# When the second eight early weight panels are loaded in a fused two-layer block kernel

**Profiler page.** How to read it: one execution, slowest core, us unless ns; L and a number is a source line. 1 busy time by engine, 2 the same in 40 slices (tenths; PEclk the granted TensorE clock), 3 DMA queues, 4 the chain that set the end, 5 groups by cost and what they waited for, 6 DMA issues and landing times.

```text
span 496.5 us, 7951 instructions
## 1 busy us (share of the span) xinstructions
PE 460.9 (93%) x2754; PEld 289.2 (58%) x2754; DVE 346.6 (70%) x934; ACT 213.8 (43%) x444; POOL 151.4 (31%) x154
## 2 busy tenths in 40 slices
PE   8979978994689899999999999999999999999993
PEld 7868857994689544454644445464445465444453
DVE  4988955873488596977656995737798745677543
ACT  4679914662356796631345221137312134512120
POOL 1878674647573070201063120127020101000000
PEclk9999986999799999999999999999999999999997
DMA  8977532695564599031242131005033002023001
GB/s 285 367 273 251 162 96 77 197 302 180 155 202 132 170 311 297 28 102 29 62 128 64 44 84 44 0 1 167 24 84 86 0 1 84 13 59 100 23 1 50
DMA packets 34483, 58.83 MB, mean 118 GB/s; under 512 B 4545, under 2 KB 18369, under 8 KB 34370
## 3 DMA queue, kind: packets, MB, share of 16 engines
q1 hardware_dynamic: 29776, 47.12, 29.4%
q0 software_dynamic: 3840, 10.49, 7.4%
q10 hardware_dynamic: 818, 0.61, 0.4%
HBM read 47.85 MB, written 14.42 MB: 125 GB/s over the span
## 4 chain that ended last, share of the span: by engine, by line
PE 67%; DVE 12%; another core or an unknown queue 3%; issue 2%; ACT 2%; DMA 1%; POOLq 0%
PE bank L2088 18%; PE bank L2089 17%; PE bank L2058 6%; PE bank L2061 6%; PE bank L1665 4%; PE bank L1667 4%; PE bank L1666 3%; PE bank L2119 3%; PE bank L2120 3%; DVE peak L1366 2%; PE bank L1902 2%; DVE Bh L1358 2%; DVE stage L1307 2%; PE bank L1905 1%
## 5 line engine op out<-in xcount | busy, mean ns | idle before, releaser
L1639 ACT ACTIVATE sg<-bank,colv 128x512 f32<-128x512 f32 x64 | 44.0, 688 | 166.2 <-PE bank L2089 165.8
L2088 PE MATMUL bank<-Bh,Wh 128*128 128x512 f16 x256 | 97.1, 379 | 0.4 <-DVE Bl L1361 0.4
L2088 PE MATMUL bank<-Ah,Wh 128*128 128x512 f16 x256 | 97.1, 379 | 0.0
L2089 PE MATMUL bank<-Al,Wh 128*128 128x512 f16 x256 | 97.0, 379 | 0.0
L2089 PE MATMUL bank<-Bl,Wh 128*128 128x512 f16 x256 | 97.0, 379 | 0.0
L1358 DVE TENSOR_SCALAR_CACHE_REDUCE Ah<-sg 128x512 f16<-128x512 f32 x32 | 21.9, 684 | 45.2 <-ACT sg L1639 45.2
L2088 PEld LDWEIGHTS bank<-Ah,Wh 128*128 128x128 f16 x256 | 25.0, 98 | 32.0 <-DVE Al L1342 1.8
L1665 PE MATMUL bank<-EL,turned 128*128 (+1 forms) x133 | 42.5, 320 | 0.7 <-ACT yb L1570 0.6
L2088 PEld LDWEIGHTS bank<-Bh,Wh 128*128 128x128 f16 x256 | 25.1, 98 | 30.9 <-DVE Bl L1361 1.7
L2089 PEld LDWEIGHTS bank<-Bl,Wh 128*128 128x128 f16 x256 | 25.1, 98 | 29.2
L2089 PEld LDWEIGHTS bank<-Al,Wh 128*128 128x128 f16 x256 | 25.1, 98 | 28.9
(11 more groups left out here) (311 smaller groups left out, 999.9 us busy)
## 6 DMA issues: line engine op xcount, KB each, us to landing
stage<-panels SPq DMA_DIRECT2D x44, 256.0 KB
raw_late<-panels SPq DMA_DIRECT2D x28, 256.0 KB
ES<-experts SPq DMA_DIRECT2D x16, 384.0 KB, 4.9
ys_dram<-yb SPq DMA_DIRECT2D x47, 128.0 KB
raw_early<-panels SPq DMA_DIRECT2D x16, 256.0 KB
ys_dram<-x SPq DMA_DIRECT2D x1, 1920.0 KB, 8.2
X<-x SPq DMA_DIRECT2D x3, 512.0 KB, 7.8
xb_dram<-xb SPq DMA_DIRECT2D x3, 512.0 KB, 4.3
```

What stands on the lines that cost most here:

```text
L1639: eng.activation(sg[:, (8 * layer + m) % 3, :], bank[m % 4][:, :], ACT.Gelu, scale=colv[:, c + m:c + m + 1]).then_inc(f_act[m], 1)
L2088: mm(bank[m % 4][:, :], w[:, kk, :], h[0][:, k, :], start=k == 0, stop=False)
L2089: ins = mm(bank[m % 4][:, :], w[:, kk, :], h[1][:, k, :], start=False, stop=k == FK - 1 and not general)
```

**Old kernel.**

| what | value |
|---|---|
| time, median of 3 (lowest, highest) | 500.13 us (499.41, 500.27) |
| profiled execution | 498.33 us, span 496.5 us |
| PE busy | 460.9 us (93%) |
| DVE busy | 346.6 us (70%) |
| ACT busy | 213.8 us (43%) |
| mean granted PE clock | 0.978 |
| chain that ended last | PE 67%, DVE 12%, another core or an unknown queue 3%, ACT 2% |

**Computes.**

```python
x = x + tanh(g_xattn[0]) * L0_xattn(layernorm(x), ctx, ctx)
# experts: y = sum over the top 2 of comb * (silu(h @ w1[e]) * (h @ w3[e])) @ w2[e]
x = x + tanh(g_ffn[0]) * L0_ffn(layernorm(x))
x = x + tanh(g_xattn[1]) * (part1 + part2 + b)        # one matmul and a mean over the context
def L1_ffn(x):                                        # weights are ternary: -1, 0, 1
    h = silu(tlin(x, w1, s1)) * tlin(x, w2, s2)       # 256 -> 1024
    h = gelu(tlin(h, h1, hs1))                        # 1024 -> 1024
    h = gelu(tlin(h, h2, hs2))                        # 1024 -> 1024
    return tlin(h, w3, s3)                            # 1024 -> 256
x = x + tanh(g_ffn[1]) * L1_ffn(layernorm(x))
```

**Modification.** The loads of panels 8 to 15 are issued by SyncE in its iterations 39, 40, ..., 46, one in each, where before they were issued in iterations 20, 22, ..., 34. The loads of panels 0 to 7, all roundings and the waits in `load_raw` stay as they are.

```diff
-PAN_AT = 8
+PAN_AT, PAN_LATE_AT = 8, 39
...
-            panel_at = [PAN_AT + 3 * (w // 2) + w % 2 if w < DVE_PAN else PAN_AT + 12 + 2 * (w - DVE_PAN) for w in range(NRAW)]
+            panel_at = [PAN_AT + 3 * (w // 2) + w % 2 if w < DVE_PAN else PAN_LATE_AT + w - DVE_PAN for w in range(NRAW)]
```

**Effect.** New time over old: 1.0142, so slower.

The changed kernel took 506.90 us (median of 10 runs) and the kernel before, run beside it on the same chip, 499.27 us. The ratio is 1.0142, with a 95% interval from 1.0103 to 1.018: slower by about 7.1 us. The ratio compares the fast runs of each kernel alone, so it need not be the quotient of the two medians. Its profiled execution took 503.92 us, with a span of 502.1 us and a mean granted PE clock of 0.971. ACT is ScalarE, PE is TensorE, PEld its weight loads, DVE is VectorE, POOL is GpSimd, and SPq is the queue of SyncE.

What follows compares the result with a forecast made beforehand. The expert blocks were taken as a ring mostly paced by PE, about 1.4 us per block, with PE-bound work after. Plus 4 us of waits minus 2 us of relief on 500.1 gave 502 us, 8 in 10 between 495.5 and 505.5.

Steps and rivals of the forecast that it cites:

- the mechanism and its pattern: Last expert blocks: panels land 2.6 to 3.5 us after release against 1.3 us lead; first, third and fifth roundings wait.
- what is lost ahead of the dense layers is not given back: Dense layers: what follows their start is PE-bound and gives nothing back, so plus 4 us stays.
- ACT's waits: Roundings in iterations 42 to 46: 1.3 to 2.2 us per wait, 3.5 to 5.5 us over five panels.
- the landing: Moved panel loads: 2.2 us on quieter queues plus some 0.4 for the row store, landing 2.6 to 3.5 us after release.
- 2.2 us for a load on quiet queues: Moved panel loads: estimated time on quieter queues, against 3.1 us seen with the DMA engines loaded.
- 0.7 us would be absorbed: Before the dense layers: about 0.7 us of ACT's waiting is absorbed, and the rest moves their start.
- The net of this term, 4 us: ACT's waiting less what is absorbed moves the start of the dense layers: plus 4 us.
- the 2 us given back: Stretch from 110 to 149 us: 2 MB leave it, minus 2 us, less sure than the loss.
- the prediction's strongest way to the other side: Remote stall loses most of 5 us, another near 131 us 2 to 3: 496 us; faster by over 0.2% given 0.33.

**Why the prediction was wrong: a relief that gave nothing measurable and a clock that was left out.**

The change moved the loads of eight weight panels, which ACT (ScalarE) rounds to f16 at the end of five of the last expert blocks and after, to just ahead of these roundings. The prediction was 502 us, 2 us slower than before, with a range from 495.5 to 505.5 us; the kernel took 506.9 us, 7.1 us above the kernel before beside it (ratio 1.0142, 1.0103 to 1.018).

**The main cause of the outcome** is that the panels land after ACT wants them. SyncE issues a panel's load behind the row store of its block, and this store waits for ACT's copy, 1.3 us ahead of the rounding; the load needed 2.8 to 3.2 us, and ACT stood 2.22, 1.93 and 1.93 us, 6.1 us in all. The dense layers started 4.96 us later for it, and the clock of PE, which fell while PE had no work, cost 1.6 us more. With the loads of the changed kernel left in their place and only the roundings moved two blocks later, the kernel took 496.8 us against 496.5 us before (ratio 0.9998, 0.9965 to 1.0032); with the loads two blocks earlier it took 496.5 us (1.0011, 0.9971 to 1.0052). With the loads one block later the one run lost 15.9 us, and ACT waited 15.0 us. The traffic itself costs nothing that can be measured: with only the roundings moved, the interval leaves it 1.6 us at most, and with the loads two blocks earlier ACT stood 0.36 us for a row store, and the time was still level.

**Right: the mechanism and its pattern.** The prediction said that the kernel would be slower, that a panel lands later after its release than the 1.3 us that ACT leaves it, that the first, third and fifth of the five roundings wait and the second and fourth hardly do, and that what is lost ahead of the dense layers is not given back. All of this was seen.

**Undersized: ACT's waits.** It said 3.5 to 5.5 us; they were 6.1 us. Two things made the term small. Its own bounds of 1.3 to 2.2 us for one wait make 3.9 to 6.6 us for three, and no reason was given for the lower sum. And the landing, put at 2.6 to 3.5 us after the release, took 3.2 to 3.6 us. The estimate in it of 2.2 us for a load on quiet queues, which no row had shown, was too low: 2.8 to 3.2 us were measured in the changed kernel, where two such loads overlap, about the 3.1 us seen earlier under load, and 2.5 to 2.8 us with one at a time (the loads one block later). It said that 0.7 us would be absorbed; the start of the dense layers came 4.96 us later, so 1.1 us of the 6.1 was. The net of this term, 4 us, was 1.0 us too small.

The Trainium skill, "SBUF — State Buffer", section "The DMA setup-cost knee", says that a transfer pays about 2 us whatever its size, mostly for its completion, and gives 2 us plus the bytes at 436 GB/s. By that formula 256 KB would be 2.6 us, an estimate; the section adds that its formula overstates the cost at middle sizes. The traces agree with the 2.6 us for a load that is alone, 2.5 to 2.8 us, and show 2.8 to 3.2 us where two overlap.

**Left out: PE's clock.** While ACT waited, PE (TensorE) ran out of work: it was busy 0.17 us of the two from 160 to 162 us. Then its granted clock fell from 1.00 (2.4 GHz) to 0.50 (1.2 GHz), and it did so again around 174 us, when the first dense matmuls took 0.63 us instead of 0.38 us. The first dense layer took 15.5 us instead of 13.9 us. These 1.6 us stood nowhere in the sum, though the profile before showed the same thing in another place: PE was busy 3.3 us of the ten from 120 to 130 us, and its clock was 0.66 there. With the loads at blocks 37 to 44 PE kept the clock at 1.00, and the layer took 13.9 us again.

The Trainium skill, "TensorE: Matmul & The Clock Gate", section "What's actually happening", says that the throttled state is the default and that activity releases it. The trace agrees that activity brings the clock back: 0.50 after the idle stretch, 0.99 to 1.00 again from 166 us, once PE had been busy for the whole of 164 to 166 us.

**Wrong: the 2 us given back.** The prediction took 2 us off because 2 MB less were moved between 110 and 149 us, where ACT stood several microseconds for something that the profile doesn't name. The DMA share from 110 to 120 us did fall, from 0.72 to 0.52, but the unnamed waits around 120 us were 10.0 us before and 10.3 us after, a further one near 131 us stayed at 3.1 to 3.2 us, and the stretch from the load in block 18 to the copy of block 37 stayed at 49.1 us (49.2 before). So the prediction's strongest way to the other side, both waits cut and 496 us, did not come either. With the loads four blocks earlier than in the changed kernel, so that no panel was late and the relief stayed up to 145 us, the kernel was level with the one before: ratio 0.9998, and at its lower end (0.9965) a gain of 1.7 us. A gain of a microsecond stays possible, since the traces of the four kernels with moved loads or roundings show 46.9 to 48.0 us for that stretch, but 2 us were not there. The step that failed is the one from "the DMA engines are busy and an engine waits" to "less traffic ends the wait sooner". No row showed a panel's load as what ended that wait, and in the kernel before no panel load was issued from 113.5 to 128.3 us and the queue that carries them moved nothing from 121 to 126 us, while ACT stood its longest wait (5.19 us, to 126.04). What the unnamed waits are stays open.

So 4 us should have been 5, 1.6 us were missing, and the 2 us against them were not there: 5.0 + 1.6 - 0 = 6.6 us, against 7.1 us measured. The other 0.5 us stands behind the first dense layer in this pair of traces, and what made it was not found.

**What to carry to other kernels.**

A load that is released by the ring it feeds needs a lead of its whole latency from release to landing, counted in steps of the ring: here 3.2 to 3.6 us from the end of ACT's copy, three blocks of 1.4 us, where the change left one. A lead of 4.1 us was enough with the loads two blocks earlier; with the roundings two blocks later one wait of 0.8 us was left. Once the lead is short, the wait is not paid on every panel, since a load released before a wait is helped by it; a kernel one block later loses that help and pays each time, so the cost jumps (6.1 to 15.0 us of waits for one block). Add to such a wait what PE's clock does after it, and take credit for less traffic only where the trace names that traffic as what ended a wait; here no panel load was even on its way during the longest wait.

**What the runs showed of the hardware that I had not expected.**

Quiet DMA engines made a 256 KB load little faster: with the loads one block later the DMA share was 0.28 from 170 to 180 us, and the loads still took 2.53 to 2.80 us from issue to use, where the kernel before showed 3.1 us with the share at 0.94 (108 to 112 us). And PE's clock fell to half after a wait of only 2.01 us on PE (it ended at 162.19 us in the changed kernel), though PE had been busy for the whole of 158 to 160 us.
